# Last stage with z and gate bias as fp16 halves and another order in its slots

### What does this kernel compute?

```python
# third layer ends:
yn = (y - mu) * rsqrt(var + 1e-05) * ln_g + ln_b
x = x + transpose(yn)
# fourth layer; z_t is x at step t
def step(h, z_t):
    gate = sigmoid(h @ Wh.T + z_t @ Wz.T + b)
    h_new = tanh(h * leak + gate * z_t)
    return (h_new, h_new)
# then, on all states hs
gate = silu(_bitlinear(hs, w_gate)); up = _bitlinear(hs, w_up)
x = x + _bitlinear(gate * up, w_down)      # each _bitlinear rounds its input to 8 bits per token
```

### Which lines change?

z is split once into an fp16 high and low half. ScalarE makes the high halves of 256 tokens at a time, between the normalisations, and VectorE the low halves; the last stage begins when all 16 are there. The z weights and the gate bias are split into fp16 halves too, with scales by their largest values, so that a z product is two bias matmuls and twelve small fp16 matmuls in place of one and four in fp32. The order inside a slot is another on TensorE, ScalarE and VectorE: the z product of the second step comes right behind the first step, the gate and up products are in two halves at either side of the second step, and the down product goes to another PSUM bank and has a double buffer for its input.

```diff
+            act.wait_ge(sg("w3_own"), W3_OWN)
+
+            def z_high(g):
+                act.wait_ge(sg("x3_done"), KB * (g + 1))
+                z = slice(CC * g, CC * (g + 1))
+                act.activation(zsp[:, 0, :, z], res[:, :, z], ACT.Identity, scale=s_z).then_inc(sg("z_hi"), 1)
+
             for u in range(NT):
                 act.activation(htok[:, u], htok[:, u], ACT.Identity, bias=nmr[:, u:u + 1], scale=rstd[:, u:u + 1])\
                    .then_inc(sg("yn"), 1)
+                if u % 2 == 1 and u >= 5:
+                    z_high((u - 5) // 2)
+            for g in range(NT // 2 - 2, NT // 2):
+                z_high(g)
...
+            def z_low(g):
+                dve.wait_ge(sg("z_hi"), g + 1)
+                z = slice(CC * g, CC * (g + 1))
+                dve.scalar_tensor_tensor(zsp[:, 1, :, z], res[:, :, z], s_z, zsp[:, 0, :, z], ALU.mult, ALU.subtract)\
+                   .then_inc(sg("z_lo"), 1)
+
             for g in range(NT // 2):
                 back(g)
+                if g >= 3:
+                    z_low(g - 3)
+            for g in range(NT // 2 - 3, NT // 2):
+                z_low(g)
...
-        bias3 = view(area_s, 4096, KB, N)
+        bias3 = [narrow(F16, area_s, 4096 + 64 * j, 64, KB, N) for j in range(2)]
+        wzhi, wzlo = (narrow(F16, area_s, 5632 + 256 * j, 256, KB, D) for j in range(2))
+        zsp = half_words(area_q, 0, 2 * KB * TOK // 2, 2, KB, TOK)
+        s_z, s_g3, s_wh3, s_wz3 = (small[:, j:j + 1] for j in range(8, 12))
+        W3_OWN = 20
...
-            power_of_two(dve, 2, 0)
-            dve.tensor_scalar(w3hi, w3h, mx[:, 10:11], None, ALU.mult).then_inc(sg("w3_own"), 1)
-            dve.wait_ge(sg("w3_own"), 1)
-            dve.scalar_tensor_tensor(w3lo, w3h, mx[:, 10:11], w3hi, ALU.mult, ALU.subtract).then_inc(sg("w3_own"), 1)
-
-            dve.wait_ge(sg("w3_own"), 2)
-            for w in (w3h, w3z):
-                dve.tensor_scalar(w, w, mx[:, 10:11], HS, ALU.mult, ALU.mult).then_inc(sg("w3_own"), 1)
-            dve.tensor_scalar(ginv, mx[:, 11:12], 0.5, None, ALU.mult).then_inc(sg("w3_own"), 1)
-            dve.tensor_scalar(bias3, vec[:, B3:B3 + KB].unsqueeze(2).to_broadcast([P, KB, N]), mx[:, 10:11], HS,
-                              ALU.mult, ALU.mult).then_inc(sg("w3_own"), 1)
+            cnt = [0]
+
+            def done(i, wait=True):
+                cnt[0] += 1
+                i.then_inc(sg("w3_own"), 1)
+                if wait:
+                    dve.wait_ge(sg("w3_own"), cnt[0])
+
+            dve.wait_ge(sg("wmax"), 1)
+            top, rtop, lim = mx[:, 4:8], mx[:, 8:12], mx[:, 12:15]
+            done(dve.tensor_scalar(top.bitcast(U32), mx[:, 0:4].bitcast(U32), 0x7F800000, None, ALU.bitwise_and))
+            done(dve.tensor_scalar(top, top, 2.0 ** -60, None, ALU.max))
+            done(dve.reciprocal(rtop, top))
+            done(dve.tensor_scalar(lim[:, 0:1], rtop[:, 0:1], WS * HS, None, ALU.mult), False)
+            done(dve.scalar_tensor_tensor(lim[:, 1:2], rtop[:, 1:2], 2.0 ** 26, rtop[:, 3:4], ALU.mult, ALU.mult), False)
+            done(dve.tensor_scalar(lim[:, 2:3], rtop[:, 2:3], 2.0 ** 13, None, ALU.mult), False)
+            done(dve.tensor_scalar(s_z, rtop[:, 3:4], 2.0 ** 13, None, ALU.mult))
+            done(dve.tensor_reduce(s_g3, lim, AX, ALU.min))
+            done(dve.tensor_scalar(s_wh3, s_g3, 1.0 / HS, None, ALU.mult), False)
+            done(dve.scalar_tensor_tensor(s_wz3, s_g3, 2.0 ** -13, top[:, 3:4], ALU.mult, ALU.mult), False)
+            done(dve.reciprocal(ginv, s_g3))
+            done(dve.tensor_scalar(ginv, ginv, 0.5, None, ALU.mult), False)
+            bcols = vec[:, B3:B3 + KB].unsqueeze(2).to_broadcast([P, KB, N])
+            done(dve.tensor_scalar(w3hi, w3h, s_wh3, None, ALU.mult), False)
+            done(dve.tensor_scalar(wzhi, w3z, s_wz3, None, ALU.mult), False)
+            done(dve.tensor_scalar(bias3[0], bcols, s_g3, None, ALU.mult))
+            done(dve.scalar_tensor_tensor(w3lo, w3h, s_wh3, w3hi, ALU.mult, ALU.subtract), False)
+            done(dve.scalar_tensor_tensor(wzlo, w3z, s_wz3, wzhi, ALU.mult, ALU.subtract), False)
+            done(dve.scalar_tensor_tensor(bias3[1], bcols, s_g3, bias3[0], ALU.mult, ALU.subtract))
+            done(dve.tensor_scalar(w3h, w3h, s_g3, None, ALU.mult), False)
+            assert cnt[0] == W3_OWN - 1
             dve.tensor_scalar(leak[:], vec[:, ALPHA:ALPHA + KB], -1.0, 1.0, ALU.mult, ALU.add).then_inc(sg("w3_own"), 1)
-            dve.wait_ge(sg("w3_own"), 7)
+            dve.wait_ge(sg("w3_own"), W3_OWN)
...
-                pe.matmul(bank[s][:, 0:KB * N], ident, bias3.rearrange("p k n -> p (k n)"), start=True, stop=False)
-                for b in range(KB):
-                    for k in range(KB):
-                        pe.matmul(sums(b, s), w3z[:, k, b * P:(b + 1) * P], res[:, k, bass.ds(t * N, N)],
-                                  start=False, stop=False)
+                flat = lambda x: x.rearrange("p k n -> p (k n)")
+                pe.matmul(bank[s][:, 0:KB * N], identb[:], flat(bias3[0]), start=True, stop=False)
+                pe.matmul(bank[s][:, 0:KB * N], identb[:], flat(bias3[1]), start=False, stop=False)
+                for w, half in ((wzhi, 0), (wzlo, 0), (wzhi, 1)):
+                    for b in range(KB):
+                        for k in range(KB):
+                            pe.matmul(sums(b, s), w[:, k, b * P:(b + 1) * P], zsp[:, half, k, bass.ds(t * N, N)],
+                                      start=False, stop=False)
...
-            pe.wait_ge(sg("x3_done"), KB * NT // 2)
-            pe.wait_ge(sg("w3_own"), 7 + KB)
+            pe.wait_ge(sg("z_lo"), NT // 2)
+            pe.wait_ge(sg("w3_own"), W3_OWN + KB)
             zw_product(0, 0)
+
+            def gate_up(c, half):
+                if from_second(c):
+                    pe.wait_ge(sg("u2"), 2 * c + half - 1)
+                for bk, w in ((4 + 2 * half, wgq), (5 + 2 * half, wuq)):
+                    for k in range(KB):
+                        mm = pe.matmul(bank[bk][:], xqt[:, k, :], w[:, k, half * 512:half * 512 + 512],
+                                       start=(k == 0), stop=(k == KB - 1))
+                mm.then_inc(sg("gu"), 1)
 
             def slot(i, par=None):
                 par = i % 2 if par is None else par
                 live = st["S"] is not None
                 if live:
                     step(2 * i, 0)
-
-                if st["F2"] is not None:
-                    pe.wait_ge(sg("xq"), st["F2"] + 1)
-                if st["X4"] is not None:
-                    pe.wait_ge(sg("ot"), st["X4"] + 1)
-                f, c = st["F1"], st["F3"]
+                    zw_product(2 * i + 1, 1)
+                f, c, a_, d = st["F1"], st["F2"], st["A"], st["F3"]
                 if f is not None:
+                    if c is not None:
+                        pe.wait_ge(sg("xq"), c + 1)
                     pe.wait_ge(sg("h3"), 2 * f + 2)
                     for k in range(KB):
                         mm = pe.transpose(bank[2][:, k * P:(k + 1) * P], h3[1 - par][:, k], ident)
-                    if c is None:
-                        mm.then_inc(sg("b2_full"), 1)
-                if c is not None:
-                    pe.wait_ge(sg("aqt"), 2 * c + 2)
-                    for b in range(IB):
-                        mm = pe.matmul(bank[2][:, D:2 * D], aqt[:, b, :], wdq[:, b, :],
-                                       start=(b == 0), stop=(b == IB - 1))
-                    mm.then_inc(sg("b2_full"), 1)
-                if live:
-                    zw_product(2 * i + 1, 1)
-                c = st["A"]
-                if c is not None:
-                    pe.wait_ge(sg("aq"), 2 * c + 2)
-                    if st["X4"] is not None:
-                        pe.wait_ge(sg("x4"), st["X4"] + 1)
-                    for b in range(IB):
-                        mm = pe.transpose(bankh[3][:, b * P:(b + 1) * P], low_half(aq[1 - par][:, b * P:(b + 1) * P]), identb[:])
-                    mm.then_inc(sg("f3_t"), 1)
-                c = st["F2"]
+                    mm.then_inc(sg("f1_t"), 1)
                 if c is not None:
                     if live:
                         pe.wait_ge(sg("tg3"), 2 * i + 1)
                         mm = pe.transpose(bankh[0][:, 2 * P + k * P:2 * P + (k + 1) * P],
                                           low_half(xq[par][:, k * P:(k + 1) * P]), identb[:])
                     mm.then_inc(sg("f2_t"), 1)
+                if a_ is not None:
+                    pe.wait_ge(sg("aq"), 2 * a_ + 2)
+                    if st["X4"] is not None:
+                        pe.wait_ge(sg("x4"), st["X4"] + 1)
+                    for b in range(IB):
+                        mm = pe.transpose(bankh[3][:, b * P:(b + 1) * P], low_half(aq[1 - par][:, b * P:(b + 1) * P]), identb[:])
+                    mm.then_inc(sg("f3_t"), 1)
+                if c is not None:
```

(133 more changed lines are left out.)

### What did one profiled run look like?

How to read it: one execution, slowest core, us unless ns; L and a number is a source line. 1 busy time by engine, 2 the same in 40 slices (tenths; PEclk the granted TensorE clock), 3 DMA queues, 4 the chain that set the end, 5 groups by cost and what they waited for, 6 DMA issues and landing times.

```text
span 1023.0 us, 39528 instructions
## 1 busy us (share of the span) xinstructions
PE 891.8 (87%) x16371; PEld 746.7 (73%) x16402; DVE 708.6 (69%) x2187; ACT 615.0 (60%) x1267; POOL 73.6 (7%) x87
## 2 busy tenths in 40 slices
PE   7998779999999999999988939588688888888885
PEld 3443769999999999999987739446476676666763
DVE  2345657777777777777775296667848888888884
ACT  2554556666666666666655541089826766777776
POOL 0000000000000000000000002850011111111110
PEclk9999899999999999999999979789869999999997
DMA  9400000000000000000000410030000000000000
GB/s 335 177 1 0 3 3 4 4 0 0 0 0 0 0 0 0 0 0 0 1 4 2 166 32 2 1 117 7 1 1 2 12 21 18 13 21 10 21 21 31
DMA packets 10496, 26.29 MB, mean 26 GB/s; under 512 B 1088, under 2 KB 7488, under 8 KB 9280
## 3 DMA queue, kind: packets, MB, share of 16 engines
q1 hardware_dynamic: 10432, 25.38, 6.7%
HBM read 21.18 MB, written 4.19 MB: 25 GB/s over the span
## 4 chain that ended last, share of the span: by engine, by line
PE 41%; DVE 25%; ACT 11%; issue 9%; POOL 2%; DMA 1%; DVEq 1%; ACTq 1%; SPq 0%
PE bank L633 17%; PE bank L677 7%; PE bank L1566 3%; PE bank L1517 3%; DVE area_x L1725 2%; PE bank L1064 2%; DVE h L824 2%; DVE shi L827 2%; POOL h L1341 2%; ACT area_s L715 2%; ACT h L1190 2%; PE bank L1131 2%; ACT tc L722 1%; PE bank L985 1%; PE bank L1577 1%
## 5 line engine op out<-in xcount | busy, mean ns | idle before, releaser
L633 PE MATMUL bank<-shi,area_h 128*128 128x64 f16 x4096 | 198.9, 194 | 7.7 <-DVE shi L827 7.6
L633 PE MATMUL bank<-area_x,area_w 128*128 (+1 forms) x6144 | 201.5, 193 | 4.1 <-issue 3.1
L633 PEld LDWEIGHTS bank<-shi,area_h 128*128 128x128 f16 x4096 | 188.6, 99 | 9.4 <-DVE shi L827 8.4
L633 PEld LDWEIGHTS bank<-area_x,area_w 128*128 128x128 f16 x6144 | 190.7, 98 | 6.3 <-issue 5.8
L715 ACT ACTIVATE area_s<-bank,tiny 128x256 f32<-128x256 f32 x256 | 107.2, 469 | 114.6 <-PE bank L633 113.4
L633 PE MATMUL bank<-slo,area_h 128*128 128x64 f16 x2048 | 138.3, 194 | 0.0
L633 PEld LDWEIGHTS bank<-slo,area_h 128*128 128x128 f16 x2048 | 126.2, 99 | 0.0
L677 PE MATMUL bank<-area_x,area_w 128*128 128x256 f16 x576 | 72.2, 276 | 19.5 <-DVE area_x L852 17.2
L809 DVE SCALAR_TENSOR_TENSOR area_s<-area_s 128x128 f32<-128x128 f32 x128 | 36.8, 288 | 62.4 <-ACT area_s L715 62.4
L824 DVE SCALAR_TENSOR_TENSOR h<-area_s,tc 128x128 f32 (+1 forms) x128 | 37.3, 291 | 59.2 <-ACT tc L722 59.2
L537 ACT COPY bank<-area_x 128x512 f32<-128x512 f32 x128 | 74.2, 582 | 0.0
(11 more groups left out here) (245 smaller groups left out, 1712.7 us busy)
## 6 DMA issues: line engine op xcount, KB each, us to landing
h<-in_xt SPq DMA_DIRECT2D x8, 512.0 KB, 12.1
out_xt<-res SPq DMA_DIRECT2D x16, 256.0 KB, 2.5
area_w<-in_wqkv SPq DMA_DIRECT2D x1, 3072.0 KB, 10.1
area_x<-in_low SPq DMA_DIRECT2D x8, 256.0 KB, 11.7
h<-in_wh SPq DMA_DIRECT2D x2, 1024.0 KB, 14.5
h<-in_wx SPq DMA_DIRECT2D x2, 1024.0 KB, 15.6
area_s<-in_wsm SPq DMA_DIRECT2D x2, 768.0 KB, 8.5
area_h<-in_wo SPq DMA_DIRECT2D x1, 1024.0 KB, 11.1
```

What stands on the lines that cost most here:

```text
L633: mm = pe.matmul(gbank(l, s)[:, b * N:(b + 1) * N], w[:, k, b * P:(b + 1) * P], src(k), start=False, skip_group_check=True, stop=(last and ...
```

### How fast was the old version?

| | |
|---|---|
| time, median of 3 runs | 1026.2 us (1023.51 to 1028.1) |
| time of the profiled execution | 1024.79 us |
| its span in the profile | 1023.0 us |
| TensorE busy | 891.8 us, 87% |
| VectorE busy | 708.6 us, 69% |
| ScalarE busy | 615.0 us, 60% |
| GpSimd busy | 73.6 us, 7% |

### What was expected?

ScalarE was taken to bound the normalisations ending stage three, and a loop through three engines the last stage. Terms +11 +1 -10 -4 gave about -2, so 1023 us, range 1009 to 1036.

### What happened to the run time?

Change in run time: -1.2%.

The changed kernel takes 1012.75 us (1012.19 to 1013.77), the one before 1024.86 us in the same comparison; the ratio is 0.9881 (1.2% faster), 95% interval 0.9856 to 0.9905. The profiled spans are 1011.1 and 1023.0 us.

The account below looks back on a forecast made before the run.

Parts of the forecast that it names:

- The extra splits of weights and bias: Before the first normalisation: splitting the z weights and gate bias on VectorE may add 1 us.
- The cost of the halves: Normalisations ending stage three: 16 high halves on ScalarE add 11 us; low halves run beside on VectorE, only the last shows.
- The early steps: Dozen last-stage steps before the slots are full: a third of a microsecond less in each, -4 us.
- The full slots: Last stage, 26 full slots: each falls from 7.92 to 7.55 us, 0.37 less, about 10 us in all.
- The mechanism: Full slots: VectorE's idle time can be won, but it still waits for the second state's tanh and ScalarE has little slack.
- a floor of 6.94 us: Full slots: with VectorE's work the same, a slot can't go under 7.92 less its 0.98 us idle.
- The end: The rest after the 24 full slots compared: forecast at 0, with no term of its own in the sum.
- The strongest rival to the forecast: Full slots: new order only exchanges waits, slots stay at 7.92, about 1034 us; no own chance, slower overall given 0.25.
- The forecast's line for slots near 7.1: Full slots: if they came near 7.1 us, the kernel would take about 1012 us; no chance of its own.

### Why was the prediction right about the range, and why its sum was too small?

**Main cause.** The kernel became 12 us faster because a full slot of the last stage (two steps of the recurrence and the feed-forward work beside them) went from 7.98 to 7.25 us, 17.6 us over 24 slots, and the first 12 steps took 5.2 us less; together that is more than the 12.0 us that the new fp16 halves of z cost before the last stage begins. The slot became shorter in the main because VectorE no longer waits for the second gate, a wait of 0.90 us in each slot before. A wait of 0.38 us for the second state's tanh came in its place, so VectorE's idle time fell by 0.52 us a slot; the other 0.21 us is its recorded busy time, which fell from 6.81 to 6.60. The wait for the gate came mainly from TensorE's queue: between VectorE's quantised tile and the second gate stood, one after another, two transposes, the whole down product, the second step's z product, and more transposes. In the kernel before, the chain of waits reads (start us, us, what):

```profile
874.20 0.44 PE bank L1560 x2
874.64 0.87 PE bank L1566 x8
875.51 0.22 PE bank L1514 x2
875.73 0.84 PE bank L1517 x8
876.57 0.45 PE bank L1577 x8
877.02 0.13 PE bank L1585 x2
...
877.90 0.38 ACT area_x L1623
```

Between the last two rows stand ScalarE's copies of the transposes and of the down product, 0.47 us each, which come ahead of the gate in its written order. The new order moves work on TensorE, ScalarE and VectorE at once; how much each engine's part gives was not tried apart.

The two halves of the change attack the same wait, and either alone removes most of it: of 21.7 us in 24 slots, fp16 alone leaves 5.0 and the new order alone none (VectorE then waits 0.50 us a slot for the states' tanh). With the new order alone, z in fp32, a slot took 7.30 us; with fp16 alone, in the old order, 7.41 us; with both, 7.25 us. In the presence of the new order, fp16 gave the slots only 0.05 us more.

**Point by point.**

The extra splits of weights and bias were forecast at +1; the stretch ahead of the first normalisation grew by 1.8 us, and by 1.3 with either half of the change alone. What in it grew was not tried.

The cost of the halves was forecast at +11, as 16 high halves of 0.7 us on ScalarE, with the low halves beside them on VectorE and only the last of these showing. It was +12.0. ScalarE is the limit of that tail, as said: from the first normalisation to the end of the fifteenth high half it takes 25.4 us where the normalisations alone took 15.84, so 9.5 us, or 0.64 for each half; the records of 0.71 us overlap a little with their neighbours. From there to TensorE's start it is 3.5 us, against 1.7 from the last normalisation before, so 1.9 more: not one low half shows there but four in a row, 2.73 us. Taking the halves out brought the whole stretch back to 19.84 us from 31.82. The other 0.6 us is the first step, 2.90 us from TensorE's start to the gate instead of 2.32: it had a granted clock of 0.50, the 1.2 GHz level, where before it was 1.00, and its fp32 product with the initial state took 1.95 us instead of 1.06.

The early steps were forecast at -4, a third of a microsecond of z product in each of twelve, and gave -5.2. The size came near by luck, since the gain does not lie where the forecast put it. The fifth and the sixth step (from one gate's tanh to the next) took 4.15 and 6.31 us before and 2.78 and 2.65 after, which is 5.0 of the 5.2; the other ten gave 0.2 together. What these two steps met before was the lower clock, with TensorE nearly always busy (stretch and its length; busy us and instructions of TensorE, its weight loads, VectorE, ScalarE and GpSimd; granted clock; DMA share and GB/s):

```profile
750.00:757.00 7.00, 6.41 (x50) 6.25 (x49) 4.05 (x16) 1.72 (x5) 0.99 (x2) 0.50 0.01 2
757.00:767.00 10.00, 9.78 (x62) 7.71 (x61) 3.22 (x14) 1.93 (x6) 0.99 (x2) 0.54 0.00 0
```

A z product took 1.80 us there, and the first gate and up products, which stand in TensorE's queue ahead of a state's product, took 3.19 us for seven matmuls:

```profile
762.72 3.19 PE L1601 MATMUL bank<-area_w,area_x 128*128 128x512 bf16 x7 [0.22 <-issue]
```

The changed kernel begins the stage at the same lower clock (0.50 from 756 to 763 us) with TensorE busy for 5.34 of 7.00 us, a z product in fp16 takes 0.85 us there, and the granted clock is 1.00, the 2.4 GHz level, from about 766.6 us on. Its first gate and up products come after that:

```profile
770.88 0.81 PE L1584 MATMUL bank<-area_w,area_x 128*128 128x512 bf16 x3 [0.79 <-ACT area_x L1699]
772.34 1.03 PE L1584 MATMUL bank<-area_w,area_x 128*128 128x512 bf16 x4
```

So most of this gain is the clock: with z still in fp32, the four steps that follow these two in the kernel before, at a granted clock of 1.00, took only 2.47 to 3.35 us each. It comes with the fp16 halves. With the new order alone the fifth and sixth step took 5.92 and 4.17 us, at a granted clock of 0.50 and 0.57, and all twelve 41.56; with fp16 alone the twelve took 36.43. Whether the smaller z product or the start of the stage 13 us later brings it was not tried apart.

The full slots were forecast at 7.55 us, a gain of 0.37 each, and are 7.25, a gain of 0.73. This is the term that was mis-sized, and it makes most of the error: -10 us was forecast and -17.6 measured. The mechanism was named rightly: VectorE's idle time is what can be won, a wait for the second state's tanh remains in the new order, and ScalarE is close behind. The forecast put a floor of 6.94 us under the slot, which is one slot of 7.92 less VectorE's wait of 0.98 in it, and the new slot 0.61 us above that floor.

The distance is what was too large. It charged VectorE for waits on ScalarE that didn't come: its only wait of weight in the changed kernel is the 0.38 us. The floor came near by luck, because two errors in it nearly cancel. The slots before alternate between about 7.92 and 8.09 us, and the forecast read the shorter kind; over 24 slots the slot less that wait is 7.98 - 0.90 = 7.08 us. And VectorE's work was taken to be the same, but its recorded busy time fell by 0.21 us a slot. The new order did that (6.59 us with the order alone, 6.89 with fp16 alone, 6.81 before); why it does was not tried. In the changed kernel the slot less the wait is 7.25 - 0.38 = 6.87 us.

The end was forecast at no change and gave -2.9 us; 1.2 us of it lies in the last three full steps, the remainder in the drain. No term of the forecast held it.

The strongest rival to the forecast, that the new order only exchanges waits and slots stay at 7.92, is refuted: the new order alone, with z in fp32, gave 7.30. The forecast's line for slots near 7.1, about 1012 us, names the time that was measured; the slots were 7.25, and the end, which that line had at nothing, made up for part of it.

**What sets the slot now.** With VectorE's two maxima shortened from 512 to 128 columns each, one run of the changed kernel had 0.70 us less VectorE work in a slot. The slot fell from 7.25 to 7.00 us, and the chain went over to ScalarE and TensorE lines. So VectorE sets it, and the engines are near balance: the next limit is about 0.25 us behind. With the new order and z in fp32 it is mostly TensorE instead, busy 97% of the full slots, and the same shortening gave only 0.15 in one run. The Trainium skill, "Perfetto Trace Analysis", section "Identifying the Most-Contended Engine", says that the busy share of VectorE is a fair measure of how close one is to roofline, and that the matmul busy share of TensorE is not a good one. The trace agrees in the main: before, TensorE's 88% of the full slots was above VectorE's 85%, and yet the new order alone, with the same TensorE work, took 0.68 us out of a slot; now VectorE's 91% sets it. At 97%, with the order alone, TensorE's share did go with a chain of its lines.

**Is the fp16 half worth its price?** By the spans of the profiled executions, the new order alone is at 1004.5 us and the whole change at 1011.1: fp16 costs 12.0 us before the stage and gives back 5.5 in the early steps and 1.2 in the slots. The intervals of the two ratios to the kernel before, 0.9805 to 0.9881 and 0.9856 to 0.9905, overlap, and the two were not timed side by side, so that the order alone is the faster kernel is likely and not shown by times. That fp16 adds little to the slots, once the order is new, is shown.

### What carries over to other kernels?

Where a wait on the limiting engine comes from another engine's queue, shortening the work in that queue and moving it out of the way are substitutes: price each alone, since the second one finds the wait already gone. A conversion that makes a later product cheaper is paid on the engine that does the conversion; here that engine was the limit of its stage, and the price came in full, while the gain was partly covered by the reordering. When a floor for a loop is taken from one engine's idle time, check its busy time after too, and take the period over many rounds and not from one. Where a stretch has a changing clock, read its steps one by one before a gain is put down to the work that was removed: here two of twelve steps held nearly all of it.

### What did the runs show of the hardware?

In the timelines of full slots, an fp32 z product of four 64-column matmuls is recorded as eight and took 1.00 us; twelve fp16 matmuls of the same columns took 0.52. That is 0.25 against 0.04 us for one. The weight loads of the same full slots (line, engine, op, then busy us, mean ns), before and after the change:

```profile
L1517 PEld LDWEIGHTS bank<-res,g 128*128 128x128 f32 x384 | 46.7, 192 | 0.0
```

```profile
L1551 PEld LDWEIGHTS bank<-h,area_s 128*128 128x128 f16 x584 | 21.8, 98 | 0.0
```

In these rows a recorded load of 128 columns lasts 192 ns in fp32 and 98 ns in fp16, and an fp32 matmul has two of them. The fp32 loads of the transposes in the same slots are recorded at 141 ns, so the factor is not the same in all. The Trainium skill, "TensorE: Matmul & The Clock Gate", section "Weight-path perf modes — Fast Weight Load (FWL) and DoubleRow", says that full 128-column loads go faster in types other than fp32, by about two as measured on trn2; the trace agrees for the z product.
